# A DLRM tower on one core: ScalarE copies its last hot field after the next tile's columns, and three dense products of the last tile stand ahead of its last z2 units

## The chip, the cores and the metric

The kernel runs on one core of one Trainium2 chip. The metric is the device time of one execution in microseconds (us), given as the median of several runs. All arithmetic is in fp32.

## The reference

For 1024 examples the reference gathers 26 rows of 32 numbers (one from each of 26 tables), passes them through a two-layer compressed interaction network, sums over the 32 numbers, joins the result with 16 dense features and runs a three-layer perceptron:

```
e  = stack([tbl_f[ids[:, f]] for f in range(26)], axis=1)      # 1024 x 26 x 32
x1 = einsum('bik,bjk,hij->bhk', e, e, W1) + b1[None, :, None]  # h = 128
x2 = einsum('bik,bjk,hij->bhk', x1, e, W2) + b2[None, :, None]
z  = sum(concat([x1, x2], axis=1), axis=-1)                    # 1024 x 256
h  = relu(concat([z, dense_ctx], axis=1) @ W_top1 + b_top1)    # 272 -> 512
h  = relu(h @ W_top2 + b_top2)                                 # 512 -> 256
y  = h @ W_top3                                                # 256 -> 1
```

## The kernel before, in words

The batch is cut into eight tiles of 128 examples. Since the result only needs sums over the 32 numbers, W1 and W2 are first folded into weights over products of two and three fields; that takes the first third of the time. After it one pass per tile remains. Each engine runs a program of its own in the order in which it is written, and the programs meet only at semaphores.

**Rows of the tables.** GpSimd gathers rows with one indirect DMA per field (line 517), tile after tile, into two buffers. The first eight fields in the kernel's order have small tables and are called hot: for later tiles they aren't gathered but taken out of tables on the chip, as a product of a one-hot matrix with the table on TensorE (`hot(n)`, line 980), five groups, the last of which, `hot(4)`, is field seven alone. The product lands in a PSUM bank (bank 5 for group 4), and ScalarE copies it out of there into `hot_feats` (`keep_hot`, line 1133). A ninth field is done in the same way later (`warm`).

**VectorE** (`late_tile`, from line 707) copies the hot fields of a tile into `feats` (lines 715, 716), turns the gathered rows of three groups of fields into `feats` (`transpose`, lines 616 and 618; each one adds to the group's `feats_made`), and multiplies fields into `pairs` (lines 621 to 635; the ends of the two halves add to `pairs_made[1]` and `pairs_made[0]`). The third group's transposes stand behind the first half of the products. After that comes the addition of the dense part of the tile before (`add_dense`, line 735). `late_tile(3)` waits until all five hot groups are kept.

**ScalarE** in each tile (`tile`, line 1184) first drains the nine PSUM fills of the tile into `sums` (line 1147, with the small activations of the perceptron among them), then copies the next tile's fields into `blocks`, a block-diagonal layout, four instructions for the first 20 fields (`first_columns`, waits for `feats_made[2]`) and four for the last six (`last_columns`, waits for `feats_made[3]`, adds to `blocks_made`), all on line 1119, and then keeps the second perceptron layer of the tile before (line 1164). In tile 1 alone (`first`), `keep_hot(4)` stands between the drains and the columns of tile 2; it waits for `hot(4)`.

**TensorE** in each tile (`tile`, line 996): five fills of products of `pairs` and `blocks` (line 902; the first waits for `blocks_made` and `pairs_made[1]`), the last z2 units of the tile before and its z1 (lines 919, 938, 940), four more fills (line 910, behind `pairs_made[0]`), the perceptron's first layer for the tile before (lines 950, 951), the packed z2 units, the second layer (line 958) and the first z2 units (line 919). In tile 1, `hot(4)` is the last thing it does. In tile 2, the fourth fill goes into bank 5, and waits for `hot_kept`, that is for `keep_hot(4)`.

**The sync engine's queue** issues the moves of parts of `sums` to other partitions behind the drains (lines 446 to 466, and `host`, line 454); the last z2 units wait for these (`hosted_moved`).

**The end.** After tile 7's fills TensorE makes z1 into bank 0, then the last z2 units (24 matmul records), then for each of the four parts of the first layer one product with z1 and one with the dense features (lines 1075 and 1076, into banks 2 to 5), then one with z2 (line 1079), which waits for ScalarE's copy of z2 (line 1228). Here every fp32 matmul shows as two records in the trace.

Of the kernel before, what the change touches and what calls it, by code (L numbers as in the profile page):

```python
# [9 lines left out]
BATCH, FIELDS, K, H = 1024, 26, 32, 128  # L10
DENSE, TOP1, TOP2 = 16, 512, 256
P = 128
# [165 lines left out]
def dlrm_tower(nc, ids, hot_ids, table_row, warm_row, tables, dense_t, w1, w2_t, vectors, wt1, wt2, out):  # L178
    with ExitStack() as ctx:
        def sb(name, shape, dt=F32):  # L180
            return ctx.enter_context(nc.sbuf_tensor(name, shape, dt))

        def sem(name):
            return ctx.enter_context(nc.semaphore(name))
# [19 lines left out]
        z_sb = sb("z_sb", [H, 2, P])  # L204
        h1_sb = sb("h1_sb", [P, TOP1 // P, P])
        h1_dense = sb("h1_dense", [P, TOP1 // P, BATCH])
        wt1_z = sb("wt1_z", [H, 2, TOP1])
        wt1_d = sb("wt1_d", [P, TOP1])
        wt2_sb = sb("wt2_sb", [P, TOP1 // P, TOP2])
        dense_sb = sb("dense_sb", [P, BATCH])  # L210
# [26 lines left out]
        def chunks_of(i, h):  # L237
            first = sum(n for _, _, n in hot_parts[i][:h])
            return range(first, first + hot_parts[i][h][2])

        def one_hot(i, h, c, q=range(Q)):
            mem, at, _ = hot_parts[i][h]
            at += (c - chunks_of(i, h).start) * HOT_W[i]
            return mem[0:tables[i].shape[0] // HOT_CHUNKS, at + q.start * hot_n(i):at + q.stop * hot_n(i)]
# [34 lines left out]
        banks = ctx.enter_context(nc.psum_tensor("banks", [P, 8, BANK], F32))  # L279
# [24 lines left out]
        def hot_ps(n, i):  # L304
            at = sum(hot_n(j) for j in HOT_GROUPS[n] if j < i)
            return banks[:, HOT_BANKS[n], at:at + hot_n(i)]
# [7 lines left out]
            return banks[:, WARM_BANK, at:at + hot_n(i)]  # L314

        Z1_BANK, H1_BANKS, H2_BANKS = 0, (2, 3, 4, 5), (7, 1)

        vectors_loaded = sem("vectors_loaded")
        w1_loaded = sem("w1_loaded")
# [547 lines left out]
        def _(pe):  # L867
# [10 lines left out]
            for n, j in enumerate(U_ORDER):  # L878
# [6 lines left out]
                elif U_RING[n] in [dense_bank(e) for e in range(EARLY_DENSE)]:  # L885
                    pe.wait_ge(dense_kept, EARLY_DENSE)
                pe.matmul(banks[:, U_RING[n % len(U_RING)], 0:US], w2_sb[:, j, :], s1[:, 0:US],  # L887
                          start=True, stop=True).then_inc(u_made, 1)
# [27 lines left out]
            def z2(units, start=False):  # L916
                for unit in units:
                    n = z2_rows(unit)
                    last = pe.matmul(z_ps[:, 1, :], wr[0:n, unit, :], sums[0:n, unit, :],  # L919
                                     start=(start and unit == units[0]), stop=(unit == Z2_LAST[-1]))  # L920
                return last
# [9 lines left out]
            def z2_last(g, t):  # L931
                pe.wait_ge(hosted_moved, (g * 2 + (t + 1)) * (16 * HOST_DMAS))
                return z2(Z2_LAST)

            def z1(g, t, z1_ps):
                pe.wait_ge(cross_s_moved, (g * 2 + (t + 1)) * (16 * 2))
                pe.wait_ge(cross_m_moved, (g * 2 + (t + 1)) * 16)
                pe.matmul(z1_ps, wr[0:ONE_S, 0, :], sums[0:ONE_S, 0, :], start=True, stop=False)
                for c, n in enumerate(CROSS_ROWS):
                    last = pe.matmul(z1_ps, wr[0:n, CROSS_UNIT + c, :], sums[0:n, CROSS_UNIT + c, :],  # L940
                                     start=False, stop=(c == 1))
                return last
# [19 lines left out]
            def outputs(c, tiles):  # L962
# [2 lines left out]
                                     start=(c == 0), stop=(c == TOP2 // P - 1))  # L965
                return last

            def hot(n):

                before = [m for m in range(n) if HOT_BANKS[m] == HOT_BANKS[n]]  # L970
                if before:
                    pe.wait_ge(hot_kept, before[-1] + 1)
                pe.wait_ge(hot_tables_loaded[n], 16 * len(HOT_GROUPS[n]))
                for i in HOT_GROUPS[n]:
                    size = tables[i].shape[0] // HOT_CHUNKS
                    for h in range(HOT_PARTS):
                        pe.wait_ge(hot_ready, i * HOT_PARTS + h + 1)
                        for c in chunks_of(i, h):
                            for q in range(Q):
                                last = pe.matmul(hot_ps(n, i)[q * K:(q + 1) * K, :], hot_tables[0:size, i, c, :],  # L980
                                                 one_hot(i, h, c, range(q, q + 1)),
                                                 start=(c == 0), stop=(c == HOT_CHUNKS - 1))
                        last.then_inc(hot_made, 1)
# [12 lines left out]
            def tile(g, t, first=False):  # L996
# [16 lines left out]
                if first:  # L1013

                    hot(3)
# [8 lines left out]
                if first:  # L1024
                    hot(4)
# [42 lines left out]
                tile(0, t)  # L1068
            g, t = 0, TILES - 1
            z1(g, t, banks[:, Z1_BANK, 0:P]).then_inc(last_z1_made, 1)  # L1070
            z2_last(g, t).then_inc(z_made, 1)
            pe.wait_ge(last_z1_kept, 1)
            for m, bank in enumerate(H1_BANKS):
                ms = slice(m * P, (m + 1) * P)
                pe.matmul(banks[:, bank, 0:P], wt1_z[:, 0, ms], z_sb[:, 0, :], start=True, stop=False)
                pe.matmul(banks[:, bank, 0:P], wt1_d[:, ms], dense_sb[:, BATCH - P:BATCH], start=False, stop=False)
            pe.wait_ge(z_kept, TILES)
            for m, bank in enumerate(H1_BANKS):
                pe.matmul(banks[:, bank, 0:P], wt1_z[:, 1, m * P:(m + 1) * P], z_sb[:, 1, :],
                          start=False, stop=True).then_inc(last_h1_made, 1)  # L1080
# [3 lines left out]
            for c in range(TOP1 // P):  # L1084
                pe.wait_ge(last_h1_kept[c], 1)
                for m, bank in enumerate(H2_BANKS):
                    last = pe.matmul(banks[:, bank, 0:P], wt2_sb[:, c, m * P:(m + 1) * P], h1_sb[:, c, :],
                                     start=(c == 0), stop=(c == TOP1 // P - 1))
# [11 lines left out]
        def _(act):  # L1100
# [13 lines left out]
            def columns(g, t, n, lo, hi):  # L1114

                act.wait_ge(feats_made[n], g * 2 + (t + 1))
                for q in range(Q):
                    part = slice(q * K, (q + 1) * K)
                    last = act.activation(blocks[part, :, q, 1 + lo:1 + hi], feats[part, :, lo:hi], ACT.Copy)  # L1119
                return last  # L1120

            def first_columns(g, t):
                columns(g, t, 2, 0, B0 + BH)

            def last_columns(g, t):
                columns(g, t, 3, B0 + BH, FIELDS).then_inc(blocks_made, 1)

            def keep_hot(group):
                fields = HOT_GROUPS[group]
                act.wait_ge(hot_made, (fields[-1] + 1) * HOT_PARTS)  # L1130
                for i in fields:
                    n = min(hot_n(i), HOT_N)
                    last = act.activation(hot_feats[:, i, HOT_N - n:], hot_ps(group, i)[:, hot_n(i) - n:], ACT.Copy)
                last.then_inc(hot_kept, 1)
# [5 lines left out]
            def drain(g, t, k):  # L1140
                c, r0, n = FILLS[k]
                act.wait_ge(bank_filled, fill(g, t, k + 1))
                if c:
                    made = banks[0:ROWS[c], FILL_BANKS[k], 0:n * Q * COLS[c]].rearrange("w (h n) -> w h n", h=HALVES)
                else:
                    made = banks[0:ROWS[c], FILL_BANKS[k]:FILL_BANKS[k] + HALVES, 0:n * QH * COLS[c]]
                act.activation(  # L1147
                    sums[0:ROWS[c], UNIT0[c]:UNIT0[c] + COLS[c], :].rearrange("w c (h n) -> w h c n", h=HALVES)[
                        :, :, :, r0 * QH:(r0 + n) * QH],
                    made.rearrange("w h (n c) -> w h c n", c=COLS[c]), ACT.Copy).then_inc(bank_drained, 1)  # L1150

            def keep_z(g, t):
                act.wait_ge(z_made, g * 2 + (t + 1))
                act.activation(z_sb[:, 0, :], z_ps[:, 0, :], ACT.Copy)
                act.activation(z_sb[:, 1, :], z_ps[:, 1, :], ACT.Identity, bias=b2k[:, :]).then_inc(z_kept, 1)

            def keep_h1(g, t):
                act.wait_ge(h1_added, g * 2 + (t + 1))
                act.activation(h1_sb[:, :, :], h1_sb[:, :, :], ACT.Relu).then_inc(h1_kept, 1)
# [8 lines left out]
            def drains(g, t, first=False):  # L1168

                act.wait_ge(hosted_moved, (g * 2 + t) * (16 * HOST_DMAS))  # L1170
                act.wait_ge(cross_m_moved, (g * 2 + t) * 16)
                for k in range(P2_FILLS):
                    drain(g, t, k)
                if not first:

                    keep_z(g, t - 1)
                for k in range(P2_FILLS, len(FILLS)):
                    drain(g, t, k)
                    if k == P2_FILLS + 1 and first:
                        keep_hot(3)  # L1180
                    if k == P2_FILLS + 2:
                        keep_h1(g, t - 1)

            def tile(g, t, first=False):
                drains(g, t, first)
                if first:
                    keep_hot(4)
                first_columns(g, t + 1)
                last_columns(g, t + 1)
                keep_h2(g, t - 1)  # L1190
                if HOT0 <= t < HOT0 + len(WARM):
                    keep_warm(WARM[t - HOT0])
# [29 lines left out]
            g, t = 0, TILES - 1  # L1222
# [50 lines left out]
```

## Time and profile before

| | |
|---|---|
| median of the runs | 250.68 us |
| the profiled execution's own time | 249.83 us |
| its span, first to last instruction | 248.0 us |
| mean granted TensorE clock in it | 0.993 of full speed |
| TensorE busy with matmuls | 222.2 us, 90% of the span |
| VectorE, ScalarE, GpSimd busy | 158.2, 125.9, 153.8 us |

The span is that of one profiled execution on the core; 1.83 us of its own time lie around the span. PE is TensorE's matmuls, PEld its weight loads, DVE VectorE, ACT ScalarE, POOL GpSimd, SPq the sync engine's DMA queue. A share of busy time is a mean over stages that have different limits, so a stage is read from the chain of waits and the timeline of its stretch.

### The profile page before, as it was taken

How to read it: one execution, taken by the hardware profiler on the slowest of the kernel's cores; microseconds unless marked ns; L12 is line 12 of the kernel's file. 1: busy time of each engine (PE TensorE's matmuls, PEld its weight loads, DVE VectorE, ACT ScalarE, POOL GpSimd, SP SyncE). 2: the span in 40 equal slices, each digit the busy share in tenths (PEclk: the TensorE clock that was granted, in tenths of full speed). 3: DMA queues.
4: the chain of work that ended last, by engine and by line, in shares of the span. 5: the costliest groups of instructions: out<-in, count | busy, mean ns of one | idle time of the engine just before them, and what ended most of it. 6: DMA issues, size and time to landing. Idle time of an engine off the chain costs nothing.

```text
span 248.0 us, 9268 instructions
## 1 busy us (share of the span) xinstructions
PE 222.2 (90%) x4107; PEld 200.1 (81%) x4107; DVE 158.2 (64%) x438; ACT 125.9 (51%) x236; POOL 153.8 (62%) x162
## 2 busy tenths in 40 slices
PE   0699989869896999749999999999999999999985
PEld 0266558768695989649999999999999998999984
DVE  6979799999999969940197069229609807911001
ACT  0287754658244604273395367449537646745111
POOL 6777777887777777777777777777777750000000
PEclk9999999999999999979999999999999999999999
DMA  5960002853631441311222213212231320210200
GB/s 122 361 184 13 13 13 75 267 145 65 142 110 15 98 91 21 72 13 32 43 57 39 54 24 76 46 29 61 35 61 28 64 56 9 60 37 14 60 3 1
DMA packets 15043, 16.80 MB, mean 68 GB/s; under 512 B 4977, under 2 KB 12866, under 8 KB 15003
## 3 DMA queue, kind: packets, MB, share of 16 engines
q1 hardware_dynamic: 10043, 13.66, 19.8%
q0 software_dynamic: 4960, 2.55, 7.6%
q8 instruction: 32, 0.52, 0.9%
q14 instruction: 8, 0.07, 0.1%
HBM read 10.51 MB, written 0.00 MB: 42 GB/s over the span
## 4 chain that ended last, share of the span: by engine, by line
PE 79%; DVE 7%; ACT 5%; DMA 4%; issue 2%; SPq 1%; DVEq 0%
PE banks L919 21%; PE banks L902 14%; PE banks L910 14%; PE banks L887 6%; PE banks L958 4%; PE banks L980 4%; PE banks L950 3%; ACT blocks L1119 3%; PE banks L951 3%; PE banks L1053 2%; DMA sums<-sums 2%; DMA dense_sb<-in_dense_t 2%; DVE u_mem L587 2%; DVE u_mem L739 2%; DVE wr_mem L587 2%
## 5 line engine op out<-in xcount | busy, mean ns | idle before, releaser
L517 POOL DMA_INDIRECT rows<-in_tbl,idx x155 | 152.3, 982 | 47.9 <-issue 46.0
L1147 ACT ACTIVATE sums<-banks 75x504 f32<-75x504 f32 (+2 forms) x72 | 49.8, 702 | 41.4 <-PE banks L910 23.7
L919 PE MATMUL banks<-sums,wr_mem 115*128 115x128 f32 (+3 forms) x496 | 60.1, 277 | 1.3 <-DMA sums<-sums 0.7
L919 PEld LDWEIGHTS banks<-sums,wr_mem 115*128 115x128 f32 (+3 forms) x496 | 57.2, 192 | 2.1 <-DMA sums<-sums 0.9
L902 PE MATMUL banks<-blocks,pairs 128*75 128x72 f32 x512 | 37.6, 235 | 8.2 <-ACT blocks L1119 8.2
L735 DVE TENSOR_TENSOR h_sb<-banks,h_dense 128x512 f32<-128x512 f32 x7 | 4.8, 691 | 62.2 <-PE banks L951 62.2
L902 PEld LDWEIGHTS banks<-blocks,pairs 128*75 128x75 f32 x512 | 36.9, 153 | 9.3 <-ACT blocks L1119 6.6
L1119 ACT ACTIVATE blocks<-feats 32x640 f32<-32x640 f32 (+1 forms) x64 | 36.3, 568 | 9.2 <-DVE banks L618 8.3
L910 PE MATMUL banks<-blocks,pairs 64*59 64x54 f32 (+1 forms) x2048 | 35.7, 219 | 2.1 <-issue 1.6
L910 PEld LDWEIGHTS banks<-blocks,pairs 64*59 64x59 f32 (+1 forms) x2048 | 32.9, 132 | 5.0 <-issue 3.0
L635 DVE TENSOR_TENSOR pairs<-banks,feats 128x512 f32<-128x512 f32 (+3 forms) x32 | 33.8, 1056 | 0.0
L629 DVE TENSOR_TENSOR pairs<-banks,feats 128x128 f32<-128x128 f32 (+8 forms) x116 | 30.6, 333 | 0.1
L870 PE MATMUL banks<-dense_sb,wt_d 128*128 128x512 f32 x16 | 9.1, 720 | 8.7 <-DMA dense_sb<-in_dense_t 8.7
L587 DVE TENSOR_SCALAR one_hot<-hot_idx,row_sb 125x768 f32<-125x768 int32 (+2 forms) x28 | 16.2, 648 | 0.8 <-PE banks L980 0.8
L887 PE MATMUL banks<-s,wr_mem 128*128 128x358 f32 x52 | 16.3, 474 | 0.0
L739 DVE TENSOR_TENSOR u_mem<-u_mem 128x24 f32<-128x24 f32 (+19 forms) x89 | 15.9, 255 | 0.0
L887 PEld LDWEIGHTS banks<-s,wr_mem 128*128 128x128 f32 x52 | 10.3, 199 | 6.7 <-issue 1.3
L616 DVE STREAM_TRANSPOSE feats<-rows 128x192 f32<-128x192 f32 (+3 forms) x27 | 14.0, 517 | 0.9 <-DMA rows<-in_tbl,idx 0.9
L1112 ACT ACTIVATE u_mem<-banks 128x358 f32<-128x358 f32 x26 | 12.2, 469 | 3.4
L958 PE MATMUL banks<-h_sb,wt_sb 128*128 128x128 f32 x112 | 13.7, 275 | 0.0
L980 PE MATMUL banks<-one_hot,hot_tables 125*32 125x192 f32 (+2 forms) x272 | 12.2, 329 | 1.6 <-issue 0.8
L870 PEld LDWEIGHTS banks<-dense_sb,wt_d 128*128 128x128 f32 x16 | 3.5, 224 | 12.3 <-DMA dense_sb<-in_dense_t 8.7
(79 smaller groups left out, 216.7 us busy)
## 6 DMA issues: line engine op xcount, KB each, us to landing
rows<-in_tbl,idx POOLq DMA_INDIRECT x155, 2.5
sums<-sums SPq DMA_DIRECT2D x8, 216.0 KB
hot_tables<-in_tbl SPq DMA_DIRECT2D x8, 125.0 KB
sums<-sums SPq DMA_DIRECT2D x8, 120.0 KB
wr_mem<-in_w_t SPq DMA_DIRECT2D x1, 896.0 KB, 8.5
wr_mem<-in_w_t SPq DMA_DIRECT2D x1, 768.0 KB, 6.6
hot_idx<-in_hot_ids SPq DMA_DIRECT2D x2, 384.0 KB, 6.0
dense_sb<-in_hot_ids SPq DMA_DIRECT2D x2, 384.0 KB, 5.3
```

Source lines behind the costliest of these rows:

```text
L517: pool.indirect_dma_start(rows[t % 2][:, f * K:(f + 1) * K], None, tables[f], bass.IndirectOffsetOnAxis(ap=idx[t % 2][:, f:f + 1], axis=0) ...
L587: last = dve.tensor_scalar(one_hot(i, h, c), slots[i][0:size, 0:HOT_W[i]], row_sb[0:size, c:c + 1], None, ALU.is_equal)
L629: last = dve.tensor_tensor(places[:, :, :, at:at + n - d], upper[:, :, :, 0:n - d], lower[:, :, :, d:n], ALU.mult)
L635: return dve.tensor_tensor(to[:, :, row:row + na * nb].rearrange("p r (a b) -> p r a b", b=nb), feats_ps[:, b:b + nb, :].rearrange("p (o b ...
L887: pe.matmul(banks[:, U_RING[n % len(U_RING)], 0:US], w2_sb[:, j, :], s1[:, 0:US], start=True, stop=True).then_inc(u_made, 1)
L902: last = pe.matmul(fill_by_half(k)[:, r - r0], pairs[c][:, r, :], blocks[:, r, :, cols].rearrange("p (h q) c -> p h q c", h=HALVES), start ...
L910: last = pe.matmul(banks[ws, FILL_BANKS[k] + h, (r - r0) * (QH * COLS[c]):(r - r0 + 1) * (QH * COLS[c])], pairs[c][half, r, ws], blocks[ha ...
L919: last = pe.matmul(z_ps[:, 1, :], wr[0:n, unit, :], sums[0:n, unit, :], start=(start and unit == units[0]), stop=(unit == Z2_LAST[-1]))
L958: last = pe.matmul(h2_ps[:, m, :], wt2_sb[:, c, m * P:(m + 1) * P], h1_sb[:, c, :], start=(c == 0), stop=(c == TOP1 // P - 1))
L980: last = pe.matmul(hot_ps(n, i)[q * K:(q + 1) * K, :], hot_tables[0:size, i, c, :], one_hot(i, h, c, range(q, q + 1)), start=(c == 0), sto ...
L1119: last = act.activation(blocks[part, :, q, 1 + lo:1 + hi], feats[part, :, lo:hi], ACT.Copy)
L1147: act.activation(sums[0:ROWS[c], UNIT0[c]:UNIT0[c] + COLS[c], :].rearrange("w c (h n) -> w h c n", h=HALVES)[:, :, :, r0 * QH:(r0 + n) * Q ...
```

## The change

Two places change. In ScalarE's program for tile 1, `keep_hot(4)` moves from ahead of tile 2's columns to behind them. In TensorE's program for the last tile, the products with the dense features for three of the four parts move from behind the last z2 units to ahead of them, where they open their banks' sums; the z1 products then add to these, and the fourth dense product stays ahead of its z1 product. No instruction is added or taken away.

```diff
+        LAST_DENSE = 3
...
+            def last_dense(m):
+                pe.matmul(banks[:, H1_BANKS[m], 0:P], wt1_d[:, m * P:(m + 1) * P], dense_sb[:, BATCH - P:BATCH],
+                          start=True, stop=False)
...
             z1(g, t, banks[:, Z1_BANK, 0:P]).then_inc(last_z1_made, 1)
+
+            for m in range(LAST_DENSE):
+                last_dense(m)
             z2_last(g, t).then_inc(z_made, 1)
             pe.wait_ge(last_z1_kept, 1)
             for m, bank in enumerate(H1_BANKS):
-                ms = slice(m * P, (m + 1) * P)
-                pe.matmul(banks[:, bank, 0:P], wt1_z[:, 0, ms], z_sb[:, 0, :], start=True, stop=False)
-                pe.matmul(banks[:, bank, 0:P], wt1_d[:, ms], dense_sb[:, BATCH - P:BATCH], start=False, stop=False)
+                if m >= LAST_DENSE:
+                    last_dense(m)
+                pe.matmul(banks[:, bank, 0:P], wt1_z[:, 0, m * P:(m + 1) * P], z_sb[:, 0, :], start=False, stop=False)
...
             def tile(g, t, first=False):
                 drains(g, t, first)
+                first_columns(g, t + 1)
+                last_columns(g, t + 1)
                 if first:
                     keep_hot(4)
-                first_columns(g, t + 1)
-                last_columns(g, t + 1)
                 keep_h2(g, t - 1)
```

## Rows read from the trace of the kernel before

**Rows 1.** The page: busy time by engine, and the chain's shares by engine.
```profile
PE 222.2 (90%) x4107; PEld 200.1 (81%) x4107; DVE 158.2 (64%) x438; ACT 125.9 (51%) x236; POOL 153.8 (62%) x162
...
PE 79%; DVE 7%; ACT 5%; DMA 4%; issue 2%; SPq 1%; DVEq 0%
```
**Rows 2.** Waits of TensorE: total us, times, longest us.
```profile
PE banks L902 <- ACT blocks L1119: 8.2, 3, 4.9
```
**Rows 3.** The chain of waits in order of time: start, us, what.
```profile
101.67 2.35 PE banks L980 x64
104.05 0.30 ACT u_mem L1133
...
108.50 0.37 ACT blocks L1119
108.92 6.04 PE banks L902 x64
...
132.88 4.47 PE banks L902 x64
...
153.30 4.32 PE banks L902 x64
```
**Rows 4.** Timeline of ScalarE, tile 1's end: start, us, [idle before].
```profile
96.12 0.87 ACT L1147 ACTIVATE sums<-banks 123x864 f32<-123x864 f32 x1
...
104.25 4.61 ACT L1119 ACTIVATE blocks<-feats 32x640 f32<-32x640 f32 x8
```
**Rows 5.** Timeline of VectorE in the same stretch.
```profile
95.87 0.43 DVE L618 STREAM_TRANSPOSE banks<-rows 128x192 f32<-128x192 f32 x1
...
98.71 0.45 DVE L635 TENSOR_TENSOR pairs<-banks,feats 128x288 f32<-128x288 f32 x1
...
99.44 0.43 DVE L618 STREAM_TRANSPOSE banks<-rows 128x192 f32<-128x192 f32 x1
...
103.71 1.35 DVE L635 TENSOR_TENSOR pairs<-banks,feats 128x1152 f32<-128x1152 f32 x1
```
**Rows 6.** Stretches: us, busy by engine, then granted clock, DMA share, GB/s.
```profile
109.00:112.00 3.00, 3.00 (x24) 3.00 (x25) 0.00 (x0) 1.10 (x3) 2.24 (x3) 0.50 0.09 11
...
112.00:113.00 1.00, 1.00 (x16) 1.00 (x16) 0.00 (x0) 0.43 (x1) 0.69 (x2) 0.92 0.13 16
...
153.00:174.00 21.00, 20.79 (x423) 20.20 (x422) 11.60 (x29) 12.35 (x23) 15.95 (x17) 1.00 0.25 47
```
**Rows 7.** Timeline of all engines, the last tile's end.
```profile
231.62 2.66 SPq L454 DMA_DIRECT2D sums<-sums  x2
...
234.93 0.61 PE L940 MATMUL banks<-sums,wr_mem 126*128 126x128 f32 x4
...
236.26 2.95 PE L919 MATMUL banks<-sums,wr_mem 128*128 128x128 f32 x24 [0.72 <-DMA sums<-sums]
...
239.25 0.37 ACT L1228 ACTIVATE z_sb<-banks,b2k 128x128 f32<-128x128 f32 x1 [3.39 <-PE banks L919]
239.27 0.39 PE L1076 MATMUL banks<-dense_sb,wt_d 128*128 128x128 f32 x2
...
240.83 1.06 PE L1079 MATMUL banks<-z_sb,wt_z 128*128 128x128 f32 x8
```
**Rows 8.** Sync queue, timeline at tile 1's end.
```profile
98.64 2.91 SPq L454 DMA_DIRECT2D sums<-sums  x2
```
**Rows 9.** The gathers, by stretch: ns min/median/max, first and last start.
```profile
L517 POOL DMA_INDIRECT rows<-in_tbl,idx x75: 940/944/985, 109.2 to 201.6; - x75
...
L517 POOL DMA_INDIRECT rows<-in_tbl,idx x10: 944/1228/2132, 45.3 to 59.7; - x10
```
**Rows 10.** The gathers of the whole trace: time from issue to landing.
```profile
DMA to landing us min/median/max: 2.2/2.5/6.5
```
**Rows 11.** Timeline of VectorE, tile 7: hot fields, then third group's transpose.
```profile
206.83 0.46 DVE L715 COPY feats<-u_mem 128x288 f32<-128x288 f32 x1
...
211.72 0.55 DVE L616 STREAM_TRANSPOSE feats<-rows 128x192 f32<-128x192 f32 x1
```

## The prediction

> **What bounds the kernel now.** I read the page first. TensorE is busy for 90% of the span and carries 79% of the chain that ended last [rows 1], so a microsecond counts where TensorE stands still or runs slowly while others hold it. Next come TensorE's waits. Past the preparation one stands out: its fills on line 902 waited three times for ScalarE's columns, 8.2 us in all and once for 4.9 [rows 2]. The chain in order of time puts that one between tile 1 and tile 2: TensorE ends `hot(4)` at 101.67 + 2.35 = 104.02, ScalarE keeps it at 104.05, copies tile 2's columns until 108.87, and TensorE goes on at 108.92 [rows 3]. In the steady tiles line 902 follows the tile before without such a gap. The reader should see that ScalarE did nothing in the 7.06 us from 96.99, the end of its last drain, to 104.05 [rows 3, 4]: it stood at `keep_hot(4)` with the columns queued behind it. Last I read the stretch after the stop and the end of the last tile. The five fills of tile 2 took 6.04 us, those of tile 3 and 4 4.47 and 4.32 [rows 3], and from 109 to 112 the granted clock was 0.50, the lower level (1.2 GHz), as against 1.00 (2.4 GHz) in a steady tile [rows 6].
>
> **Part 1, ScalarE's order.** No instruction is new; the question is when the columns can run. The first four need `feats_made[2]`: the second group's transpose ends at 95.87 + 0.43 = 96.30. The last four need `feats_made[3]`, at 99.44 + 0.43 = 99.87 [rows 5]. ScalarE is free at 96.99. The eight take 4.61 us as a block [rows 4], so without a wait they end near 101.6, and the wait for the third group costs nothing, as the first four (0.75 each, by their share of the block) end just at 100. That is 2.4 us ahead of the end of `hot(4)`. TensorE's other condition for tile 2's first fill, `pairs_made[1]`, is there at 98.71 + 0.45 = 99.16 [rows 5]. So TensorE runs on at 104.02: **4.9 us go** (108.92 - 104.02).
>
> What is late next? `keep_hot(4)` still runs at 104.05 for 0.30 us [rows 3]; the fourth fill of tile 2, which needs bank 5, comes after three fills, 21 of 32 rows of 4.32 us or 2.8 us after 104.02, so it finds it done. Behind `keep_hot(4)` stand the second layer's two activations and tile 2's drains; the second layer is read only in tile 2's perceptron step, and the first drain comes at about 105.0, when the first fill is ready too (7 of 32 rows, 0.95 us). The drains also need tile 1's moves of `sums`: their issue ends at 98.64 + 2.91 = 101.55 [rows 8]; in tile 7 the same two issues ended at 234.28 and let TensorE go at 236.26 [rows 7], 1.98 later, which gives 103.5 here. VectorE's second half of products ends at 105.06 [rows 5], and is wanted only after fills, z2 and z1. All of it is in time.
>
> **Part 1, the clock.** The stop goes, and what followed it was the half clock: the trace shows it at 109 to 112 right after a stop of 4.9, back to 0.92 by 112 to 113, and 1.00 in the steady tiles [rows 6]. The fills then take what they take in tile 3 or 4: 6.04 - 4.47 = 1.57 or 6.04 - 4.32 = 1.72. I take **1.6**, from tile 3, the nearest in time. The low end is 0, if the clock falls for another reason. The page "TensorE: Matmul & The Clock Gate" of the Trainium skill (Part 1) holds that the low clock is the default and that activity lifts it; by that the term is whole, by a fall without cause it is 0, and these rows stand with the page.
>
> **Part 2, the dense products.** z1 of the last tile ends at 234.93 + 0.61 = 235.54, and the z2 units wait 0.72 us for a move that lands at 236.26 [rows 7]. A product of this shape comes every 0.223 us: from 239.27 to 240.83 there are seven of them [rows 7]. Three take 0.67, so they run from 235.54 to 236.21, inside the wait, with 0.05 to spare. Behind z2, five products stand where eight stood: **0.67 us go**. The next limit is ScalarE's copy of z2, ended at 239.62 [rows 7]; five products from 239.05 end at 240.17, so it isn't met. Between the ends: 0 if the three start so late that they push z2 by their own length, 0.67 if they fit. I take 0.67.
>
> **Downstream.** All of tiles 2 to 7 comes 6.5 us earlier. VectorE and ScalarE follow TensorE in each tile, so they shift with it. GpSimd doesn't: it gathers without a break, 75 gathers from 109.2 to 201.6 [rows 9], one every 1.25 us, as its row numbers come in ahead. The last lands at 201.6 + 2.5 = 204.1 [rows 9, 10]. Tile 7's transposes of that group start at 211.72 [rows 11] and would start at 205.2. It is in time by 1.1 us; tile by tile before that the margin is larger, since a late tile costs GpSimd 17 gathers or 21.2 us and TensorE 20.4 (132.88 to 153.30 [rows 3]).
>
> **Sum.** 4.9 + 1.6 + 0.67 = 7.2. The profiled execution took 249.83 (span 248.0 and 1.83 around it), so its counterpart takes 242.6. The median of the runs is 0.85 above it; with the same distance I predict **243.5**.
>
> **Rivals.**
>
> *The last gathers land late.* Gathers took up to 6.5 us to land [rows 10]. If the last one does, it lands at 208.1, 2.9 us after it is wanted, and TensorE waits that long ahead of tile 7: 246.4. Against it: the median is 2.5, and a delay counts only above 1.1. For it: the margin is the smallest of the kernel. Chance 0.08, half of it above 245.7.
>
> *VectorE's copies hold up the gathers.* Tiles 3 to 7 each begin with a copy of the hot fields from SBUF to SBUF, 0.46 us [rows 11], now beside other gathers. If each lengthens a gather by its length, five of them are 2.3 us; the last gather lands at 206.4, 1.2 late: 244.7. The trace speaks against it: among 75 gathers beside five such copies none took over 0.985 us against a median of 0.944 [rows 9]. The Trainium skill's "SBUF — State Buffer" (Who interferes with whom) has the rule behind this: VectorE and GpSimd share a pair of ports, and an instruction that takes it shuts the other engine out until it ends. In that stretch the trace doesn't show it. Chance 0.04.
>
> *The clock falls all the same*, for instance after another short stop near tile 2. Then 1.6 stay: 245.1. Against it: the mean clock of 0.993 over 248.0 us leaves 1.7 us lost in all, about what the one stretch behind the stop explains. Chance 0.05.
>
> *The columns aren't early.* The last four columns take 1.5 us, so a third group's transposes that ended after 102.5 in place of 99.87 would begin to give the stop back, and at 107.4 it would be whole, and with it the half clock; only part 2 would be left: 250.0. Nothing that VectorE needs ahead of them changes. Chance 0.03.
>
> *Slower: the gathers become the bound.* With TensorE ahead, every later tile leans on GpSimd. If its gathers slow down as they did between 45 and 60 us, when the median was 1.228 against 0.944 us [rows 9], the 75 gathers take 21 us longer, the last lands at 225, and the time goes to some 264. Before's time less part 2 is reached when the last lands at 211.72, that is at 0.10 us more for each; 2% above it at 0.18 more. Against it: the same VectorE and DMA work stood beside these 75 gathers, and none was over 0.985. Chance 0.02.
>
> **How the numbers follow.** The forecast keeps 0.78. A measurement can tell about 2% here, 5.0 us: faster means under 245.7. Forecast, copies, clock and half of the late landings lie under it, 0.91; I take 0.87, because a wait that I don't see would only have to take back 2.2 us. Slower has the last rival's 0.02. The rest, 0.11, is within 2%. The range's low end is the upper ends of all terms against the profiled execution's own time, 249.83 - 4.9 - 1.72 - 0.67 = 242.5, and 0.3 for the spread; the high end, 246.0, takes in the clock, the copies and most of the late landings.
>
> **What would show it.** In the profile after, ScalarE's eight columns of tile 2 stand between 97 and 102, TensorE shows no wait for line 1119 at tile 2, line 902 of tile 2 takes 4.3 to 4.5 us with a clock of 1.00, and three products of the dense features lie between z1 and z2 of the last tile, with z2 starting within 0.1 us of the landing of its move. I am wrong if TensorE stops at the start of tile 2 on something else, or if VectorE's transposes of tiles 6 and 7 wait for gathers, with the columns and line 902 waiting behind them.

## The result and the profile after

The changed kernel takes 244.63 us, median of its runs, against 250.99 for the kernel before beside it: a ratio of 0.9746 (95% interval 0.9700 to 0.9792), faster by 2.5%. The forecast was 243.5 with a range of 242.2 to 246.0. Its profiled execution took 244.0 us with a span of 242.2 (before: 249.83 and 248.0). The ratios here leave disturbed executions out, though medians include them.

The waits of TensorE come first (total us, times, longest us); it answers to [rows 2].

```profile
PE banks L904 <- ACT blocks L1128: 3.7, 2, 2.4
```

The wait of 4.9 us is gone; two shorter ones for the same columns, at tiles 0 and 1, are left (the fills are now on line 904, the columns on 1128). The chain in order of time (start, us, what), against [rows 3]:

```profile
102.64 2.31 PE banks L986 x64
104.95 4.47 PE banks L904 x64
...
127.22 4.47 PE banks L904 x64
...
148.27 4.32 PE banks L904 x64
...
209.78 4.32 PE banks L904 x64
```

`hot(4)` and tile 2's first fill now touch, and the fills take what they take in tile 3. ScalarE's and VectorE's timeline there, against [rows 4, 5]:

```profile
96.85 0.87 ACT L1156 ACTIVATE sums<-banks 123x864 f32<-123x864 f32 x1
...
97.62 3.04 ACT L1128 ACTIVATE blocks<-feats 32x640 f32<-32x640 f32 x4
...
100.44 0.44 DVE L620 STREAM_TRANSPOSE banks<-rows 128x192 f32<-128x192 f32 x1
...
100.91 1.57 ACT L1128 ACTIVATE blocks<-feats 32x192 f32<-32x192 f32 x4 [0.26 <-DVE banks L620]
...
105.02 0.30 ACT L1142 ACTIVATE u_mem<-banks 128x160 f32<-128x160 f32 x1 [2.53 <-PE banks L986]
```

The columns run from 97.6 to 102.5, wait 0.26 us for the third group's transpose, and are ready 2.4 us ahead of TensorE. The stretch that stood at half clock in [rows 6], after (us, busy by engine, granted clock, DMA share, GB/s):

```profile
104.00:109.00 5.00, 5.00 (x90) 4.72 (x82) 5.00 (x14) 2.79 (x7) 3.83 (x4) 1.00 0.11 17
109.00:112.00 3.00, 3.00 (x32) 3.00 (x31) 0.60 (x2) 0.87 (x2) 2.08 (x4) 1.00 0.21 47
```

The clock is 1.00 throughout. The end of the last tile, timeline of all engines, against [rows 7]:

```profile
226.45 2.66 SPq L456 DMA_DIRECT2D sums<-sums  x2
...
229.77 0.61 PE L942 MATMUL banks<-sums,wr_mem 126*128 126x128 f32 x4
230.21 0.83 PE L971 MATMUL banks<-dense_sb,wt_d 128*128 128x128 f32 x6
...
231.13 2.94 PE L921 MATMUL banks<-sums,wr_mem 128*128 128x128 f32 x24
...
234.11 0.37 ACT L1237 ACTIVATE z_sb<-banks,b2k 128x128 f32<-128x128 f32 x1 [3.42 <-PE banks L921]
...
235.03 1.06 PE L1088 MATMUL banks<-z_sb,wt_z 128*128 128x128 f32 x8
```

The three products (line 971) lie between z1 and z2. From the start of z2 to the first product with z2 there are 3.90 us, where there were 4.57 (240.83 - 236.26): 0.67 less. z2 starts 2.02 us after the queue's issue ends, before 1.98, so it wasn't pushed.

The last gather and the third group's transposes of tile 7, timeline, against [rows 9, 11]:

```profile
201.92 0.94 POOL L519 DMA_INDIRECT rows<-in_tbl,idx  x1 [0.30 <-issue]
...
207.04 0.53 DVE L618 STREAM_TRANSPOSE feats<-rows 128x192 f32<-128x192 f32 x1
```

GpSimd's last gather starts 0.3 us later than before (201.6), the transposes 4.7 us earlier.

**Where the 5.8 us of span went.** By the two chains: `hot(4)` ended 0.93 later (104.95 against 104.02), as the preparation ahead of every edit ran later; the stop is 4.90 shorter, the fills of tile 2 are 1.57 shorter, the rest of tiles 2 to 6 gives back 0.37 (tile 7's first fill at 209.78 against 214.95, the row below from the chain of before), the way from there to z2's start 0.04, and the end wins the 0.67 above. That is 4.90 + 1.57 + 0.67 - 0.93 - 0.37 - 0.04 = 5.8.

```profile
214.95 4.32 PE banks L902 x64
```

### The profile page after: what moved, and what is told of

It is laid out like the page before. It is cut to its first block, busy times and chain, and to the rows that moved or that the text cites. A ratio compares the mean times of both kernels' runs of the same rounds, so it can differ in the third digit from the quotient of the medians.

```text
span 242.2 us, 9268 instructions
## 1 busy us (share of the span) xinstructions
PE 221.4 (91%) x4107; PEld 199.1 (82%) x4107; DVE 158.8 (66%) x438; ACT 125.9 (52%) x236; POOL 154.1 (64%) x162
## 4 chain that ended last, share of the span: by engine, by line
PE 80%; DVE 8%; DMA 4%; ACT 4%; issue 2%; SPq 1%; DVEq 0%
PE banks L921 22%; PE banks L912 14%; PE banks L904 14%; PE banks L889 7%; PE banks L960 4%; PE banks L986 4%; PE banks L952 3%; PE banks L953 3%; PE banks L1059 2%; DMA sums<-sums 2%; DMA dense_sb<-in_dense_t 2%; DVE u_mem L589 2%; DVE u_mem L741 2%; DVE wr_mem L589 2%; ACT sums L1156 2%
## 5 line engine op out<-in xcount | busy, mean ns | idle before, releaser
L904 PE MATMUL banks<-blocks,pairs 128*75 128x72 f32 x512 | 36.1, 229 | 3.7 <-ACT blocks L1128 3.7
L904 PEld LDWEIGHTS banks<-blocks,pairs 128*75 128x75 f32 x512 | 35.3, 147 | 4.7 <-issue 2.8
L912 PE MATMUL banks<-blocks,pairs 64*59 64x54 f32 (+1 forms) x2048 | 36.5, 219 | 2.4 <-issue 1.9
L912 PEld LDWEIGHTS banks<-blocks,pairs 64*59 64x59 f32 (+1 forms) x2048 | 33.6, 132 | 5.4 <-issue 3.4
```

The source lines that it names most:

```text
L904: last = pe.matmul(fill_by_half(k)[:, r - r0], pairs[c][:, r, :], blocks[:, r, :, cols].rearrange("p (h q) c -> p h q c", h=HALVES), start ...
L912: last = pe.matmul(banks[ws, FILL_BANKS[k] + h, (r - r0) * (QH * COLS[c]):(r - r0 + 1) * (QH * COLS[c])], pairs[c][half, r, ws], blocks[ha ...
```

## The experiments

**The first part alone.** ScalarE's order as changed, TensorE's program as before.

```diff
                 drains(g, t, first)
-                if first:
-                    keep_hot(4)
                 first_columns(g, t + 1)
                 last_columns(g, t + 1)
+                if first:
+                    keep_hot(4)
```

> Only the first part of the change: ScalarE keeps the eighth hot field behind tile 2's columns; the end of the last tile is as before. Theory (the stop of 4.9 us at tile 2 and the half clock behind it are nearly all of the gain): the fills of tile 2 follow hot(4) without a wait and take 4.3 to 4.5 us in place of 6.04; about 6.4 us less than before in the terms, and as the changed kernel stands 5.8 us of span below before with 0.7 of it at the end, 5.1 to 6.4 less: 244.5 to 245.8. Rival (the gain sits largely in the end of the last tile): more than 248.

Measured: 244.89 us, a ratio of 0.9742 (0.9709 to 0.9775), within what was expected of the theory. The chain shows `hot(4)` and the fills joined:

```profile
106.65 2.31 PE banks L980 x64
108.96 4.47 PE banks L902 x64
```

So nearly the whole gain is the first part's; the interval, 1.6 us wide, can't separate it from the whole change.

**The second part alone.** The changed kernel with `keep_hot(4)` put back ahead of the columns.

```diff
                 drains(g, t, first)
+                if first:
+                    keep_hot(4)
                 first_columns(g, t + 1)
                 last_columns(g, t + 1)
-                if first:
-                    keep_hot(4)
```

> Only the second part: three dense products of the last tile ahead of its last z2 units. Theory: from the start of the last z2 units to the first product with z2, 4.57 us before, there are now 3.9, and z2 starts within 0.1 us of the landing of its move; 0.7 us less than before in all, 0.3%, which timing alone can hardly tell. Rival: the products push z2 or leave the next wait (ScalarE's copy of z2) and nothing is gained.

Measured: 250.96 us, a ratio of 0.9985 (0.9943 to 1.0028): no difference that timing can tell, as said. The chain of the end tells it:

```profile
236.06 2.94 PE banks L921 x24
...
239.67 0.22 PE banks L971 x2
...
240.12 0.89 PE banks L1088 x8
```

From z2 to the first product with z2 it is 4.06 us in this view, as in the chain of the changed kernel (231.13 to 235.19). In the chain of the kernel before it is 4.74 (from 236.26), 0.68 more:

```profile
241.00 0.89 PE banks L1079 x8
```

**TensorE busy during the stop.** The kernel before; the stop stays, but TensorE works in it.

```diff
                 if first:
                     hot(4)
+                    for _ in range(5):
+                        pe.matmul(banks[:, 2, :], wt2_sb[:, 0, 0:P],
+                                  wt2_sb[:, 1:3, :].rearrange("h m n -> h (m n)"), start=True, stop=True)
```

> The kernel before, with five products of 128x512 that nobody reads put behind hot(4) in tile 1, so that TensorE works during its stop while the stop stays as long. Theory (the half clock after the stop is the price of standing still): the clock stays at 1.00, line 902 of tile 2 takes 4.3 to 4.5 us in place of 6.04, and the time falls by 1.6 us, to about 249.2. Rival (tile 2's fills are slow for another reason, such as the drains): line 902 still takes 6.0 and the time stays.

Measured: 249.81 us, a ratio of 0.9935 (0.9896 to 0.9974), or about 1.6 us. Its timeline of TensorE at the stop, the stretches of the stop and of the fills, and the fills in the chain:

```profile
109.32 4.56 PE L1027 MATMUL banks<-wt_sb 128*128 128x512 f32 x10
114.32 1.84 PE L902 MATMUL banks<-blocks,pairs 128*75 128x72 f32 x24 [0.45 <-ACT blocks L1122]
```

```profile
109.00:114.00 5.00, 4.88 (x22) 1.88 (x14) 4.81 (x12) 4.46 (x9) 3.78 (x5) 1.00 0.07 11
114.00:119.00 5.00, 4.68 (x67) 4.68 (x68) 0.00 (x0) 3.30 (x8) 3.78 (x5) 1.00 0.09 13
```

```profile
114.32 4.54 PE banks L902 x64
```

ScalarE copies the columns as late as before and the fills start 5 us after `hot(4)`, yet they take 4.54 us at a clock of 1.00. The executions say the same: of these twelve, six had a mean clock of 1.00 over the span; of the 24 of the kernel before beside them, none had more than 0.993. The half clock was the price of standing still, and it is a term of its own beside the length of the stop.

**More gathers.** The changed kernel with four gathers that nobody reads ahead of those of tile 7, 5.0 us for GpSimd.

```diff
+        spare = sb("spare", [P, 4 * K])
...
+        spare_gathered = sem("spare_gathered")
...
-            for t in range(HOT0, TILES):
+            for t in range(HOT0, TILES - 1):
                 gather(t, late=True)
+            pool.wait_ge(ids_loaded[1], (TILES // 2) * 16)
+            for f in range(4):
+                pool.indirect_dma_start(spare[:, f * K:(f + 1) * K], None, tables[f],
+                                        bass.IndirectOffsetOnAxis(ap=idx[1][:, f:f + 1], axis=0)).then_inc(spare_gathered, 16)
+            gather(TILES - 1, late=True)
```

> The changed kernel, with four more gathers (5.0 us of GpSimd) into a buffer that nobody reads, ahead of those of tile 7. It measures how much room the gathers have left. Theory (they have 2.6 us at tile 7 with a landing of 2.5 us): VectorE's transposes of the third group wait there 2.4 to 3.9 us for rows and TensorE 2.0 to 3.5, so about 2 to 3.5 us slower than the changed kernel, 246.5 to 248. Rival (GpSimd has far more room than that): no wait, no difference.

Measured: 248.55 us, a ratio of 0.9880 (0.9825 to 0.9934); the changed kernel, run beside it, had 243.21. That is 5.3 us more, beyond the expected 2 to 3.5. The chain at tile 7:

```profile
207.50 2.91 DMA rows<-in_tbl,idx
...
210.44 0.54 DVE feats L625
...
212.89 6.13 PE banks L911 x64
```

The reader should follow it downwards: the last gather's rows land 2.91 us after its issue, the transposes (line 625) start at once, the columns follow, and the fills start at 212.89. TensorE's timeline names the wait, and the stretches the clock behind it:

```profile
212.89 3.44 PE L911 MATMUL banks<-blocks,pairs 128*75 128x72 f32 x28 [4.09 <-ACT blocks L1135]
```

```profile
209.00:213.00 4.00, 0.11 (x1) 0.11 (x2) 2.46 (x8) 1.67 (x5) 0.00 (x0) 1.00 0.06 12
213.00:215.00 2.00, 2.00 (x20) 2.00 (x21) 2.00 (x7) 0.81 (x3) 0.00 (x0) 0.59 0.00 0
215.00:217.00 2.00, 2.00 (x20) 2.00 (x19) 1.42 (x2) 0.85 (x2) 0.00 (x0) 0.56 0.00 0
```

Of 5.0 us of gathers 4.09 reach TensorE, so 0.9 us of room was left in this execution, and the new stop brings the half clock with it: tile 7's fills take 6.13 us in place of 4.32, another 1.8. That is the picture of the kernel before at tile 2 [rows 3, 6], made anew at another place by another wait. My expectation counted the stop and forgot the clock.

**Tile 1's columns ahead of keeping z.** The wait of 2.4 us left at tile 1 has the same form: ScalarE stands at `keep_z(0, 0)`, which needs TensorE's z1, with the last columns queued behind it.

```diff
             first_columns(0, 1)
-            keep_z(0, 0)
             last_columns(0, 1)
+            keep_z(0, 0)
```

> The changed kernel, and in ScalarE's program tile 1's last six columns now stand ahead of keeping z of tile 0, as they are there at 74.8 us and ScalarE is free at 75.9. Theory (the same kind of stop stands there: TensorE waits 2.4 us for these columns): the wait goes, and with it 2.4 us, to about 242.2. Rival 1 (VectorE's one-hots for fields six to eight, or the gathers of tile 7, which land about 2.6 us ahead of their use in the changed kernel, take over): less than 1 us is gained and a new wait shows in tile 1, 2 or 7. Rival 2: keeping z later delays the perceptron of tile 0 and nothing is gained.

Measured: 242.12 us, a ratio of 0.9636 (0.9609 to 0.9664), against 0.9742 for the first part alone on the same chip and 0.9682 (0.9639 to 0.9725) for the changed kernel later, on another chip. In TensorE's waits the stop at tile 1 is gone, but the line holds a new one, and VectorE's waits say for what (total, times, longest):

```profile
PE banks L904 <- ACT blocks L1128: 2.6, 2, 1.5
```

```profile
DVE feats L618 <- DMA rows<-in_tbl,idx: 2.1, 2, 1.7
```

It is at tile 6: the chain shows the rows of a gather landing 4.03 us after its issue, while the queue's moves of `sums` are under way, and the transposes, columns and fills behind them.

```profile
180.92 4.03 DMA rows<-in_tbl,idx
184.97 0.54 DVE feats L618
...
187.44 4.54 PE banks L904 x64
```

The stop goes, as the theory said, and a wait of the kind that the first rival named comes: the gathers, which don't move with TensorE, take back 1.5 us in this execution. Whether the moves of `sums` stretch the landing wasn't tried.

**Fewer gathers.** The kernel of the last experiment, with the last field's gather left out in tiles 4 to 7.

```diff
+def gathered_fields(t, n):
+
+    fields = late_fields(t, n)
+    return fields[:-1] if t >= 4 and n == 3 else fields
...
-                    for f in late_fields(t, n) if late else fields:
+                    for f in gathered_fields(t, n) if late else fields:
```

> The kernel with tile 1's last six columns ahead of keeping z of tile 0, and the gather of the last field left out for tiles 4 to 7 (its rows are those of an earlier tile, so the output is not the reference's); its transposes stay. Four gathers are 5.0 us of GpSimd by tile 7. Theory (in the kernel with early columns the landing of tile 6's last gather held up TensorE for 1.5 us): the wait for rows goes and the time falls by 1 to 1.5 us, to about 240.8. Rival (that wait only hides another): the time stays at 242.1.

Measured: 241.39 us, a ratio of 0.9609 (0.9562 to 0.9655). In its profile TensorE's wait for columns is down to the one of 1.1 us at tile 0:

```profile
PE banks L910 <- ACT blocks L1134: 1.1, 1, 1.1
```

But this doesn't show that the missing gathers took the wait away, for TensorE was late in this execution from the preparation on: its clock (the third number from the end) fell there, tile 2's fills start at 105.28 (101.11 with the early columns), and tile 6's at 190.08.

```profile
54.00:60.00 6.00, 3.99 (x110) 3.67 (x111) 6.00 (x15) 1.95 (x3) 5.08 (x4) 0.61 0.20 54
```

```profile
190.08 4.32 PE banks L910 x64
```

With the early columns TensorE stood ready for tile 6 at 185.96 (187.44 less its wait of 1.48), so the gathers had 4.1 us more here without any of them left out. That gathers held up tile 6 in that execution is read from its own rows, VectorE's wait of 1.7 us for them and the chain behind it. The time is 0.7 lower, less than expected and on another chip, and the two intervals overlap: this experiment settles neither the size nor the cause.

**A fourth dense product.** `LAST_DENSE = 4` in the changed kernel.

> The changed kernel with all four dense products ahead of the last z2 units. Theory (three fill the wait for the move): z2 starts 0.1 to 0.2 us after the landing and the stretch from the landing to the first product with z2 stays within 0.1 us of 3.9. Rival (there is room for a fourth): the stretch is 0.22 shorter.

Measured, in one execution of 245.27 us:

```profile
231.71 1.06 PE L971 MATMUL banks<-dense_sb,wt_d 128*128 128x128 f32 x8
232.62 2.95 PE L921 MATMUL banks<-sums,wr_mem 128*128 128x128 f32 x24
235.40 1.06 PE L1085 MATMUL banks<-z_sb,wt_z 128*128 128x128 f32 x8
236.30 1.06 PE L1088 MATMUL banks<-z_sb,wt_z 128*128 128x128 f32 x8
```

My theory fell: the stretch is 3.68 us, 0.22 shorter, and z2 started 1.98 us after the queue's issue ended at 230.64, no later than before. The room in the wait was larger than the 0.05 that I worked out after three, because a matmul starts before the record of the one ahead of it ends: line 971 starts at 231.71, while z1's last group of records in this trace runs from 231.26 for 0.61, to 231.87.

**Both together.** The early columns with four dense products.

```diff
-        LAST_DENSE = 3
+        LAST_DENSE = 4
...
-            keep_z(0, 0)
             last_columns(0, 1)
+            keep_z(0, 0)
```

> The changed kernel with tile 1's last six columns ahead of keeping z of tile 0 and with all four dense products ahead of the last z2 units. Theory (the fourth product fits into the wait for the move as well, and the gathers set the pace of tiles 6 and 7): 0.2 us less than with the early columns alone, 241.5 to 242, at 0.960 to 0.966 of the kernel before. Rival (the columns' gain is the chip's spread): level with the changed kernel, 243 to 244.

Measured: 242.05 us, a ratio of 0.9649 (0.9580 to 0.9719), on another chip. It beats the kernel before, and its median is below both of the changed kernel's (243.21 and 244.63), though the intervals of the ratios overlap. Over the early columns alone it shows nothing that timing can tell. The theory's other half, that the gathers set the pace of tiles 6 and 7, isn't what its profile shows. With all gathers in place, TensorE's only wait for columns is the one of 0.9 us at tile 0, and tile 6's fills follow the tile before at once:

```profile
186.45 4.32 PE banks L904 x64
```

TensorE came to tile 6 0.5 us later than with the early columns alone (185.96). So the wait of 1.5 us there belongs to one execution, in which the rows took 4.03 us to land.

**The changed kernel again**, on one chip with the experiments on more gathers, fewer gathers and a fourth dense product.

> The changed kernel once more, beside the others on one chip: 243.5 to 245 by its first runs. Theory: it stands at 0.970 to 0.980 of the kernel before, level with the first part alone, and 1 to 3 us above the kernel with early columns.

Measured: 243.21 us, a ratio of 0.9682 (0.9639 to 0.9725). It is a little below the range that I gave from the first runs, in time and in ratio, and near the 243.5 predicted.

## Why the prediction was right

**What bounded the kernel** was read rightly: a stop of TensorE behind ScalarE, which stood at a wait with the columns queued behind it. The first part alone gives nearly all of the gain.

**The stop, 4.9.** It went whole: 4.90 by the two chains. The columns waited 0.26 us for the third group's transpose, where I had seen none; the 2.4 us of room took that.

**The clock, 1.6.** Measured 1.57, with the fills at 4.47 as in tile 3. The rival that the clock falls for another reason than the stop is refuted twice: with TensorE busy and the columns as late, the fills took 4.54; with a new stop of 4.09 at tile 7, 6.13.

**The dense products, 0.67.** Measured 0.67 in the timeline. The 0.05 us to spare was wrong, as the fourth product showed.

**The sum** said 242.6 for the profiled execution, which took 244.0. The 1.4 between them are not in the terms: 0.93 is the preparation, which no edit touches (in the second profile of the changed kernel `hot(4)` ended at 103.53, 1.42 earlier than in the first), 0.37 came back in tiles 2 to 6. That is a sum of differences both ways: from fills to fills tile 3 takes 21.05 us where it took 20.42, tile 4 20.21 where it took 20.87. What causes them wasn't tried. Over all executions the sum of 7.2 lies between what the two ratios of the changed kernel give, about 6.4 and 8.0 us of 251; that the forecast came within 1.1 us of one median and 0.3 of the other is in part luck, as one kernel's medians lie 1.4 apart.

**The gathers.** I put their room at 1.1 us at tile 7. In the first profile the last gather was issued at 201.92 and its transposes started at 207.04, so with a landing of 2.5 us it was 2.6; the experiment found 0.9. With more gathers VectorE was ready for the transposes at 206.10 (210.44 less its wait of 4.34), 0.9 us earlier; the last gather was issued 5.6 us later, 0.6 more than the four gathers' 5.0; and it took 2.9 us to land, 0.4 more than I had set. That leaves VectorE 0.7, and TensorE, whose wait is 0.25 shorter than VectorE's, 0.9. Both engines' starts vary from run to run, and the room at one place is a matter of a microsecond or two. The rival did not come true here, but it is real: with TensorE 2.4 us further on it came in one of two profiles, at tile 6, one tile earlier than I had looked, with a landing of 4.03.

**The slower rival**, that the gathers themselves slow down, found nothing: in the slower experiment the gathers kept their 1.25 us apart, and it was their number that told.

## What to carry to other kernels

An engine's program is a queue: find the instruction that waits longest and ask what behind it was ready, and who waits for that. A stop of TensorE can have two prices, its length and the slow stretch behind it, and both must be in the sum, also when the stop is a new one. When a stop goes, the engines that don't follow (here GpSimd's gathers at a fixed pace) come nearer to the chain by as much; work out their room tile by tile, with the longest landing.

## What the runs showed of the hardware

The stops of 4.9 us at tile 2 (the kernel before, the second part alone) and of 4.1 us at tile 7 (more gathers) were each followed by the half clock. A shorter stop can bring it too, and not in every execution. In the profile with four dense products the stop of 2.4 us at tile 1 was followed by a slow stretch (stretch, then the chain's fills of tile 1):

```profile
81.00:84.00 3.00, 3.00 (x26) 3.00 (x25) 3.00 (x6) 0.93 (x3) 2.39 (x3) 0.50 0.48 111
```

```profile
79.37 5.58 PE banks L904 x56
```

In the chain of the changed kernel, after the same stop at the same place, these fills take 3.98 us, and the clock is 1.00 there:

```profile
80.02 3.98 PE banks L904 x56
```

The prediction had taken the clock of 1.00 in the rest of one profile for a property of the kernel. It is one of a single execution. The sum had no term for it, and of the rivals only the one in which the clock falls all the same comes near it, with a chance of 0.05.

The granted clock in these rows isn't the speed everywhere. At the start of the kernel before, TensorE waits 8.67 us for its first operands; behind that wait the rows say 1.00, yet its first four records of 128x512 take 3.78 us, 0.95 each, where ten of that shape took 4.56 in the busy stop, 0.46 each. Whether the clock was low there, the rows don't say. Both kernels have this stretch (3.78 us in each chain), so it is in no term:

```profile
8.67 3.78 PE L870 MATMUL banks<-dense_sb,wt_d 128*128 128x512 f32 x4 [8.67 <-DMA dense_sb<-in_dense_t]
```
